# Moving the value products of an attention step between its two halves of score products

## The edit

A step's list of turns becomes two lists. In the middle and last frames, the first (MX, OT, OB) stands between the two halves of score products and the second (LT, Q, K, V, WO) at the end of the step; the value products stand between the halves, behind the first list. Before, the first turn of a step stood between the halves, then came the second half, the value products and any further turn. The first frame keeps its order; in the tail one OT moves to the end of its step. The other engines take the turns in the same new order.

```diff
     if not (last or tail):
-        steps[2] += [("LT", 1, 0)]
+        late[2] += [("LT", 1, 0)]
         steps[3] += [("LT", 1, 1)]
     if not first:
-        steps[3] += [("OT", -1, 2)]
+        late[3] += [("OT", -1, 2)]
...
-    return steps
+    if first or tail:
+        return {s: (steps[s][0:1], steps[s][1:] + late[s]) for s in range(16)}
+    out = {}
+    for s in range(16):
+        turns = steps[s] + late[s]
+        out[s] = [t for t in turns if t[0] in ("MX", "OT", "OB")], [t for t in turns if t[0] in ("LT", "Q", "K", "V", "WO")]
+    return out
...
# ScalarE
                     if has_p2:
                         exps(b, s, (0, 1))
-                    for one in turns[s][0:1]:
+                    for one in turns[s][0]:
                         turn(*one)
                     if has_p2:
                         exps(b, s, (2, 3))
-                    for one in turns[s][1:]:
+                    for one in turns[s][1]:
                         turn(*one)
...
# VectorE
                         row_max(b, s, 0)
-                    for one in turns[s][0:1]:
+                    for one in turns[s][0]:
                         turn(*one)
...
                         row_max(b, s, 1)
-                    for one in turns[s][1:]:
+                    for one in turns[s][1]:
                         turn(*one)
...
# TensorE
                     scores(b, s, 0, has_p1, has_p2)
-                    for one in turns[s][0:1] if not turn_first else []:
+                    for one in turns[s][0] if not turn_first else []:
                         turn(*one)
+                    if kind in ("middle", "last"):
+                        values(b, s)
                     scores(b, s, 1, has_p1, has_p2)
...
-                    if has_pv:
+                    if has_pv and kind not in ("middle", "last"):
                         values(b, s)
-                    for one in turns[s][1:]:
+                    for one in turns[s][1]:
                         turn(*one)
```

More of the change, by code:

```diff
@@ L63, in turns_of @@
     steps = {s: [] for s in range(16)}
+    late = {s: [] for s in range(16)}
     if first:
@@ L95, in turns_of @@
         steps[14] += [("K", 1, 1)]
-    return steps
+    if first or tail:
[5 more added lines that the diff above has]
+    return out
 def n_turns(kind):
-    return sum(len(v) for v in turns_of(kind).values())
+    return sum(len(mid) + len(end) for mid, end in turns_of(kind).values())
 PRO_TURNS = 4
@@ L121, in numbered @@
     out, n = {}, turn_base(b)
[L122 to L126, removed]
+    for s, halves in turns_of(kind).items():
+        out[s] = ([], [])
+        for half, turns in enumerate(halves):
+            for what, off, i in turns:
+                out[s][half].append((n, what, b + off, i))
+                n = n + 1
     return out
@@ L443, in frame @@
                 for s in range(16):
-                    for t, what, _, i in turns[s]:
+                    for t, what, _, i in turns[s][0] + turns[s][1]:
                         if what == "MX":
@@ L742, in frame @@
                         ln_rstd_pool(pool, LN_ATT + 1 + b)
-                    for t, what, bb, i in turns[s]:
+                    for t, what, bb, i in turns[s][0] + turns[s][1]:
                         if what in ("Q", "K"):
@@ L933, in tail_hook @@
             def tail_hook(ft):
-                for one in TAIL[LAG + 1 + ft] if ft < 5 else []:
+                for one in TAIL[LAG + 1 + ft][0] + TAIL[LAG + 1 + ft][1] if ft < 5 else []:
                     turn(*one)
@@ L1438, in frame @@
                     if turn_first:
-                        turn(*turns[s][0])
+                        turn(*turns[s][0][0])
                     scores(b, s, 0, has_p1, has_p2)
-                    for one in turns[s][0:1] if not turn_first else []:
+                    for one in turns[s][0] if not turn_first else []:
                         turn(*one)
+                    if kind in ("middle", "last"):
+                        values(b, s)
                     scores(b, s, 1, has_p1, has_p2)
```

## The program it belongs to

```python
q, k, v = h @ wq + bq, h @ wk + bk, h @ wv + bv      # h: modulated layer norm of x
s = (q @ k.T) * SCALE                                 # per batch and head, 512 x 512
p = exp(s - max(s)); p = p / p.sum()
x = x + (p @ v) @ wo + bo
```

## Baseline

| what | value |
|---|---|
| median of three runs | 551.82 us (548.3 to 551.88) |
| profiled execution, its own time | 549.06 us |
| its span | 546.3 us |
| TensorE matmul busy | 496.1 us (91%) |
| VectorE busy | 388.5 us (71%) |
| ScalarE busy | 290.7 us (53%) |
| chain that ended last: TensorE | 70% |
| chain that ended last: VectorE, ScalarE | 14%, 7% |

### Profiler output for the unedited kernel

How to read it: one execution, slowest core, us unless ns; L and a number is a source line. 1 busy time by engine, 2 the same in 40 slices (tenths; PEclk the granted TensorE clock), 3 DMA queues, 4 the chain that set the end, 5 groups by cost and what they waited for, 6 DMA issues and landing times.

```text
span 546.3 us, 9012 instructions
## 1 busy us (share of the span) xinstructions
PE 496.1 (91%) x3004; PEld 332.2 (61%) x3004; DVE 388.5 (71%) x615; ACT 290.7 (53%) x509; POOL 168.5 (31%) x355
## 2 busy tenths in 40 slices
PE   3677899899998999989988898899999979999996
PEld 3354444334533454334333797798988968898986
DVE  3288688978789867888874639869777997637443
ACT  2312567667576755777675545235444744253452
POOL 4135476301003100757810254223051253031200
PEclk9988899899999999999999899999999999999999
DMA  8946025332133432442010600000000000101011
GB/s 294 253 109 136 20 41 143 91 64 57 41 78 77 78 78 52 91 93 41 1 58 23 212 1 1 1 2 0 0 0 1 1 1 2 40 0 38 0 40 38
DMA packets 17248, 31.38 MB, mean 57 GB/s; under 512 B 1856, under 2 KB 7744, under 8 KB 16448
## 3 DMA queue, kind: packets, MB, share of 16 engines
q1 hardware_dynamic: 17216, 30.97, 22.5%
HBM read 11.83 MB, written 2.10 MB: 25 GB/s over the span
## 4 chain that ended last, share of the span: by engine, by line
PE 70%; DVE 14%; ACT 7%; issue 4%; DMA 2%; POOL 1%; SPq 0%; DVEq 0%; ACTq 0%; POOLq 0%
PE bank L1252 49%; PE banks L1252 16%; DVE STK L1076 3%; ACT PT L885 2%; DVE MX L1069 2%; PE banks L370 2%; DVE XN L378 1%; DVE STAT L345 1%; PE bank L1325 1%; DVE XH L363 1%; DMA PT<-in_wmod 1%; ACT STK L954 1%; ACT AO L920 1%; DMA STK<-STK 1%; DVE XN L376 1%
## 5 line engine op out<-in xcount | busy, mean ns | idle before, releaser
L1252 PE MATMUL bank<-STK 128*128 128x256 f32 (+1 forms) x1024 | 203.1, 329 | 10.9 <-ACT PT L885 8.6
L1252 PEld LDWEIGHTS bank<-STK 128*128 128x128 f32 (+1 forms) x1024 | 140.5, 190 | 87.9 <-ACT PT L885 64.4
L1069 DVE TENSOR_REDUCE MX<-banks 128x2 f32<-128x1024 f32 x128 | 154.7, 1221 | 21.6 <-PE banks L1252 20.8
L885 ACT ACTIVATE PT<-bank 128x512 f32<-128x512 f32 x256 | 139.1, 597 | 55.2 <-PE bank L1252 53.5
L1076 DVE TENSOR_TENSOR STK<-PT,STK 128x512 fp32r<-128x512 f32 (+1 forms) x68 | 57.6, 851 | 63.0 <-ACT STK L954 62.8
L1252 PE MATMUL banks<-XN,STK 128*128 128x512 f32 x384 | 101.5, 403 | 0.7 <-ACT STK L954 0.4
L1252 PE MATMUL banks<-STK 64*128 64x512 f32 x256 | 96.8, 472 | 1.8 <-DMA STK<-STK 1.4
L947 ACT ACTIVATE PT<-banks,VEC_SB 128x512 f32<-128x512 f32 x64 | 44.1, 689 | 98.4 <-PE banks L1252 95.7
L1252 PEld LDWEIGHTS banks<-XN,STK 128*128 128x128 f32 x384 | 68.7, 190 | 17.1 <-ACT STK L954 3.9
L1252 PE MATMUL bank<-PT,AO 128*32 128x512 f32 x512 | 68.8, 610 | 0.0
L355 POOL TENSOR_SCALAR VE<-MV 128x4 f32<-128x4 f32 x16 | 7.5, 468 | 148.9 <-DVE MV L349 148.9
(11 more groups left out here) (123 smaller groups left out, 509.5 us busy)
## 6 DMA issues: line engine op xcount, KB each, us to landing
STK<-STK SPq DMA_DIRECT2D x64, 256.0 KB, 4.2
PT<-in_wmod SPq DMA_DIRECT2D x1, 2560.0 KB, 12.4
X<-in_x SPq DMA_DIRECT2D x4, 512.0 KB, 13.3
WRAW<-in_w SPq DMA_DIRECT2D x2, 1024.0 KB, 6.5
PT<-in_w SPq DMA_DIRECT2D x2, 1024.0 KB, 8.2
out_y<-X SPq DMA_DIRECT2D x8, 256.0 KB, 2.2
WRAW<-in_wqkv SPq DMA_DIRECT2D x1, 768.0 KB, 6.9
PT<-in_wmod SPq DMA_DIRECT2D x1, 512.0 KB, 5.7
```

What stands on the lines that cost most here:

```text
L885: a.activation(PTV[:, kt, j, :], bank[4 + j % 2], ACT.Exp, scale=SCALE).then_inc(exp_done, 1)
L1069: v.reduce_max(MX[:, (s // 4) % 2, :, (s // 2) % 2, 2 * (s % 2) + half], PS1[:, 2 * half:2 * half + 2, :], AX_X).then_inc(s1_free, 1)
L1252: return nc.tensor.matmul(out_, lhsT, rhs, start=start, stop=stop, skip_group_check=True)
```

## Forecast, written ahead of the run

The prediction took TensorE's order of issue to bound the kernel through the attention frames. Its terms summed as 2 x 3.5 + 5 = 12 us slower, for a forecast of 563 us, range 553 to 573.

## Timing with the edit

Slower: a run takes 3.2% more time than it did.

The changed kernel takes 566.73 us (median of four runs) against 550.06 us for the kernel before, timed side by side: ratio 1.0323, 95% interval 1.0275 to 1.037. One of the four runs (578.67 us at a granted clock of 0.954, the others 0.979 to 0.986) was in a slower state, and the ratio leaves it out. The profiled execution has a span of 563.6 us against 546.3 us, 17.3 us more.

A forecast was written before the change was run, and what follows sets the result against it.

The forecast's parts named there:

- The gap that is covered twice: Middle and last frames, transpose-only steps: transposes add 0.4 to 0.6 us each, some 2.5 us a middle frame, 4 us the last.
- Steps with a projection, and plain steps, come out even: Attention steps holding a projection or no turn: no change in time, as a projection fills the gap left open.
- The waits for the shared bank: Step 8: about 0.9 us more; output beside value projection, and transposes behind a projection: perhaps 2 us a frame.
- The late layer-norm transpose saves 1 us: Middle frames: moving the layer-norm transpose late saves about 1 us a frame.
- The sum: Two middle frames at 3.5 us and 5 us more: 12 us slower, with nothing behind attention to take it up.
- The rival: Attention: exps run ahead, end gap closes, layer-norm wait saved, 549 us; chances 0.15 within 1%, 0.07 faster by over 1%.

## Review

### Why the prediction held, and where it missed

The direction and the range were met: 563 us in a range of 553 to 573 us had been forecast, and 566.7 us came. The mechanisms were named beforehand, but not with the right weights, one step failed, and part of the nearness is luck. In what follows a turn is one of TensorE's small jobs between the score products (a projection or a transpose), and the 16 steps of a frame are counted from 0. A step computes its score products in two halves; behind each half TensorE waits for exps that free a bank, unless other work lies there: these two places are the gaps.

**Main cause.** The new order brings turns that share one PSUM bank so close to one another that TensorE stands while ScalarE or VectorE empty the bank or copy out what stands ahead in their queue. Such waits grew from 2.9 to 11.7 us, 8.8 of the 18.2 us by which the change lengthened the three frames that it touches (two middle ones and the last); 8.2 of the 8.8 us lie in the middle frames. In the second middle frame the five steps where two turns are now neighbours or a transpose follows a projection (steps 3, 7, 8, 10 and 15) are 5.6 us of the frame's 6.7 us, and 4.6 us of that are such waits (0.93, 1.06, 0.76, 0.90 and 0.98 us); with step 8 of the last frame and steps 7, 8, 10 and 15 of the first middle frame it is 11.8 of the 18.2 us, 9.0 us of them such waits. They come with the new lists of turns: with these alone, and the value products in their old place, the waits of turns were 12.2 us, and with the value products alone moved 3.9 us.

**The second part** is the wait for exps, which grew from 4.1 to 12.5 us, by 4.6 us in the two middle frames and 3.8 us in the last. When the exps of these frames were cut to a quarter in both kernels, it fell to 0.9 us in the changed one; a middle frame still grew by 5.9 instead of 6.7 us, and 5.0 us of that lay in the same five steps. In the last frame, where only one pair of turns meets, the open gap is the larger part: four steps with a lone transpose are 2.5 of its 4.9 us. When the pairs of turns in two steps were parted and transposes that stood alone moved to the end of their steps, 8.7 of the 18.2 us came back, although the value products stayed between the halves; waits of both kinds fell, so that run does not tell the two parts from each other.

The Trainium skill, page Perfetto Trace Analysis, section Matmuls, says that independent groups of matmuls should rotate through different PSUM banks so that the emptying of one overlaps the next group. The trace agrees as far as it shows the price of one shared bank, 0.69 to 1.06 us for the turns that meet in steps 7, 8, 10 and 15; no run here gave the turns a second bank.

**The gap that is covered twice.** The prediction said that value products and transposes would now lie in the same gap behind the first half, that the gap at the step's end would open, and that a 0.65 us transpose would so cost 0.6 us and a transpose of the maxima 0.4 us. The first size was right: the four steps of the last frame with one such transpose cost 0.61 to 0.64 us each. The second, for which no row was given, was too large: 0.14 to 0.33 us in five of the six such steps of the second middle and the last frame, while the sixth got 0.09 us shorter. A plain step's 0.8 us of gap was read as lying wholly between the halves. A half that waits for nothing takes 0.66 us (178.46 to 179.12 in the kernel before), so of the plain step's 1.18 and 0.91 us for its halves 0.5 us of gap lie between them, and 0.25 us inside the second half. With only the value products moved and every turn in its old place, the three frames grew by 18.8 us, so the gap is dear by itself; in the change, a projection or a layer-norm transpose covers it again in nine steps of a middle frame, as the prediction assumed.

**Steps with a projection, and plain steps, come out even.** Nearly: plain steps of the last frame take 3.01 to 3.19 us against 3.09 us, steps 6 and 14 of the second middle frame changed by no more than 0.02 us, steps 5 and 13, which follow a step with an open end, by 0.26 to 0.28 us.

**The waits for the shared bank.** The wait in step 8, where the transpose of the maxima now follows another transpose at once, was forecast as 0.9 us and is 0.69 to 0.76 us. The other places were named (the output projection beside a value projection, a transpose behind a projection), but sized at 2 us a frame: step 10 costs 0.78 us, and steps 7 and 15 grow by 1.36 and 1.27 us, with 1.06 and 0.98 us of wait. This is the term that was mis-sized: 2 us were put for it (2.9 us with step 8 counted besides), and in the second middle frame steps 7, 8, 10 and 15 hold 3.7 us of such waits and grew by 4.8 us, waits for exps included. The prediction put the last of these down to ScalarE's copy alone; in the trace the bank of a K projection is read by ScalarE and after it by VectorE, and the transposes start 0.13 us after VectorE's end (194.73 to 194.86). A wait in step 3 was not named at all.

**The late layer-norm transpose saves 1 us.** This step, that a layer-norm transpose at the end of step 2 instead of between its halves would spare a middle frame a wait, failed. Step 2 took 4.86 us before and 5.01 us after: the wait of 1.1 us for VectorE's normalised rows is gone, but the two halves of its scores wait for the row maxima behind VectorE's layer-norm work, 0.26 and 0.86 us. VectorE works there without a break from 172.80 to 177.58 us, on the normalised rows and then three row maxima, so moving TensorE's wait saved nothing. Step 3 got dearer by 0.79 us: ScalarE copies the value products out behind the layer-norm turn, at 177.63 us although they were done at 174.1 us, and the transposes of the outputs wait 0.93 us for it. The Trainium skill, page PSUM — Partial Sum Buffer, section Engine vs sequencer instructions, says that ScalarE's and VectorE's queues are strict first in, first out; the trace agrees: the copy starts at 177.63 us, when ScalarE's work for the turn ahead of it (176.95 to 177.73 us) is about done.

**The sum.** The terms named for a middle frame (2.5 and 2 us, less 1 us) make the 3.5 us that was put into the sum if the 0.9 us of step 8 is within the 2 us, and 4.4 us if it stands beside them; measured were 6.6 and 6.7 us. The last frame was put at 5 us and measured 4.9 us. The 3.1 to 3.2 us that each middle frame was put too low are the 6.2 us by which 12 us fell short of 18.2 us. The time itself came out nearer (563 against 566.7 us) by luck, because the kernel before ran at 550.06 us in the paired runs, 1.8 us below the figure that the forecast started from, and the first frame came out 1.1 us earlier.

**The rival.** The strongest case against (549 us: the exps run ahead, the open gap at the end closes, the layer-norm wait is saved) did not come: in the three frames of the change the exps are waited for 27 times instead of 10, and the layer-norm saving is nil.

### What to carry to other kernels

When an in-order engine waits twice in a step for another engine's result, each gap needs one filler. Moving a large filler from one gap to the other opens the gap that it leaves; here the small ones changed places with it, and either move alone cost as much as both. Before moving small pieces of work, list what each holds (a bank, a place in another engine's queue) and how long it takes to be free again, and keep that distance to the next piece that wants it; covering a gap with a piece that makes the next piece wait gives the time back.

### What was not expected

The two parts of the change do not add: in the three traced frames the moved value products alone cost 18.8 us, the new lists of turns alone 19.2 us, and both together 18.2 us.

TensorE's granted clock fell in a stretch where no single wait was longer than 0.69 us (1.00 is 2.4 GHz, its lower level 1.2 GHz is half). With only the value products moved, the tail of the attention ran at a mean of 0.60 (us from the span's start, then length, busy us of PE, PEld, DVE, ACT and POOL, granted clock, DMA share, GB/s):

```profile
268.00:292.00 24.00, 20.90 (x121) 9.01 (x121) 17.48 (x20) 14.13 (x28) 12.95 (x25) 1.00 0.12 23
292.00:309.00 17.00, 15.43 (x53) 5.97 (x53) 8.29 (x20) 8.94 (x18) 2.56 (x2) 0.60 0.18 63
```

Value products took 1.93 us there instead of 1.06 us, as at the lower of the clock's two levels, and all from the tail on took 4.8 us longer than in the kernel before; in the 24 us ahead of the fall TensorE was busy for 20.90 us. The tail of the changed kernel, with four waits of 0.68 to 0.69 us, kept a clock of 1.00. What sets it off was not tried.
